# Self-attention on one Trainium2 core: neighbouring key tiles weighed together, in another order within a chunk

## The chip, the cores and the metric

The kernel runs on 1 core of one Trainium2 chip. The metric is the device time of one execution in microseconds, as the median of several runs.

## The reference

Two layers run one after the other on x of 2 x 2048 x 512. The first is a causal cross-attention with a feed-forward; the second has a causal self-attention, a cross-attention with 77 keys and a feed-forward. The change lies in the causal self-attention of the second layer:

```python
def _attend(q, k, v, causal):
    scale = HD ** (-0.5)
    scores = jnp.einsum('bhqd,bhkd->bhqk', q, k) * scale
    if causal:
        sq, sk = (scores.shape[-2], scores.shape[-1])
        mask = jnp.tril(jnp.ones((sq, sk), bool))
        scores = jnp.where(mask, scores, -jnp.inf)
    w = jax.nn.softmax(scores, axis=-1)
    out = jnp.einsum('bhqk,bhkd->bhqd', w, v)
...
qkv = _lin(h, attn_qkv_w, attn_qkv_b)
q, k, v = jnp.split(qkv, 3, axis=-1)
a = _attend(_heads(q), _heads(k), _heads(v), causal=True)
```

There are 16 heads of 32 features, two sequences of 2048 tokens, and 512 features.

## The kernel before

`stage_self` computes this self-attention. Its work falls into 8 groups (w): 2 sequences times 4 groups of four heads. Each group has 4 chunks (q) of 512 queries. Chunk q needs the key tiles of 128 keys up to its own end, so it has 4(q+1) of them: 4q in front of the diagonal, and 4 diagonal ones, which cover 512, 384, 256 and 128 queries. One key tile of one chunk is a **unit**; a group has 4 + 8 + 12 + 16 = 40 units, the stage 320. An **index** below is a unit's place in its chunk, from 0.

For a unit the engines do this:

- TensorE writes the scores of the four heads (`score`, L1152), one matmul per head, into three PSUM banks used in turn (`SC` = 3).
- ScalarE takes the exponential of each (`exp`, L1093) into one of six buffers of `sa_pt` in SBUF (`PT` = 6). The row maximum was put into the query operand beforehand, as a 97th row.
- GpSimd zeroes the masked triangle of a diagonal unit (`cut_unit`, L986).
- TensorE multiplies the four heads by the values (`weigh`, L1170): each head uses 32 columns of the array, and the four heads run side by side. For the softmax's denominator it does the same again with a matrix of ones (L1179), or GpSimd adds the unit into `sa_acc` (`add_unit`, L1003, two halves), in which case one more such product closes the chunk (L1186). The units that GpSimd adds are the **summed** ones, 2, 5 and 7 of them in chunks 1, 2 and 3.

The row maxima of the chunks to come are found at the same time. An **item** (`run_item`, L1140) is a score matmul with queries and keys exchanged, 128 queries by up to 512 keys, into three other PSUM banks (`MP` = 3), and VectorE reduces it to a maximum (L1046, or L1049 with the mask added). A group has 160 items and four transposes of the maxima (L1128).

The order on TensorE is written out by a planner, ahead of time. A **step** is the four scores of one unit. `planned` gives each step a number of items, in proportion to `unit_cost`, a table of estimated nanoseconds; `parts` spreads them over the four scores. After the second score of step g, unit g - 2 is weighed:

```python
for h, lot in enumerate(parts(g)):
    score(g, h)
    for i in lot:
        run_item(i)
    if h == 1 and g >= 2:
        weigh(g - 2)
```

Within a chunk, `order_of` puts the units as q tiles in front of the diagonal, then one diagonal tile, four times over.

When a chunk is done, ScalarE copies its output and its denominator out of PSUM (`leave_out` L1099, `leave_den` L1105), behind the third and the fourth exponential of the next chunk's index 1. SyncE's queue issues the loads and stores, placed by step number: the row of maxima (`put_row`) in the step that holds its item, the queries of a later chunk at index 1, the denominator's three transfers at indices 2, 5 and 6, and the store of the output at index 8 (counted on into the chunk after, where there are fewer). GpSimd follows the unit order: the add of a unit, its cut, and at index 7 the multiplication of the output (L1008).

Of the kernel before, what the change touches and what calls it, by code (L numbers as in the profile page):

```python
# [32 lines left out]
CH = 512  # L33
NCH = TOK // CH
TT = CH // P
# [687 lines left out]
def stage_self(nc, st, c, block, banks, mem, entry, v_in, att_out):  # L723
# [3 lines left out]
    STACK = 3 * DH  # L727
    PT, QR, MP, SC, AR, SR = 6, 4, 3, 3, 2, 3
    LAG, MARGIN, EARLY = 6, 2, 10
    SUMMED = {1: (1, 1, 0, 0), 2: (2, 2, 1, 0), 3: (2, 2, 2, 1)}  # L730

    def order_of(q):
        out = []
        for d in range(TT):
            out += [d * q + i for i in range(q)] + [q * TT + d]
        return out

    UNITS = [(w, q, k) for w in range(NW) for q in range(NQ) for k in order_of(q)]
    CHUNKS = [(w, q) for w in range(NW) for q in range(NQ)]
    first_unit = {}  # L740
# [4 lines left out]
    unit_at = {unit: g for g, unit in enumerate(UNITS)}  # L745
# [4 lines left out]
    def is_diagonal(q, k):  # L750
        return k >= q * TT

    def start_of(q, k):
        return max(0, k - q * TT) * P

    def summed_of(q):
        off = [k for k in order_of(q) if not is_diagonal(q, k)]
        return [k for i, k in enumerate(off) if i % q < SUMMED[q][i // q]]

    adds = []  # L760
    add_reading = {}
    for w, q in CHUNKS:
        ks_ = summed_of(q)
        for j in range(1, len(ks_)):
            if j == 1:
                add_reading[unit_at[w, q, ks_[0]]] = len(adds)
            add_reading[unit_at[w, q, ks_[j]]] = len(adds)
            adds.append((w, q, ks_[0] if j == 1 else None, ks_[j], j == len(ks_) - 1))
    last_add = {(w, q): n for n, (w, q, _, _, last) in enumerate(adds) if last}
    sums = [(w, q) for w, q in CHUNKS if q > 0]  # L770
    sum_number = {wq: n for n, wq in enumerate(sums)}
# [17 lines left out]
    def item_cost(i):  # L789
        if items[i][0] == "row":  # L790
            return 300
        _, w, q, h, t, block_ = items[i]
        return width_of(q, t, block_) + 150

    def unit_cost(g):
        w, q, k = UNITS[g]
        width = (CH - start_of(q, k)) / CH
        return 950 * width + 1200 * width + (860 * width if k not in summed_of(q) else 0)

    def planned():  # L800
        before = row_at[0, 0] + 1 + EARLY
# [26 lines left out]
    def parts(g):  # L828
        todo = STEPS[g]
        return [todo[len(todo) * h // HG:len(todo) * (h + 1) // HG] for h in range(HG)]  # L830
# [16 lines left out]
    out = banks[:, 6, :]  # L847
# [273 lines left out]
    def _(pe):  # L1121
# [22 lines left out]
        def score(g, h):  # L1144
            w, q, k = UNITS[g]
            n, u, start = chunk_of(w, q), w % 2, start_of(q, k)
            if h == 0 and k == q * TT and w < 2:
                pe.wait_ge(minus_set, w * NQ + q + 1)
            if h == 0 and g == first_unit[w, q]:
                pe.wait_ge(row_loaded[n % 2], (n // 2 + 1) * 16)  # L1150
            wait(pe, exp_done, g * HG + h + 1 - SC)
            pe.matmul(sc[:, (g * HG + h) % SC, start:CH], ks[u][k // TT][0:STACK + 1, h, k % TT * P:k % TT * P + P],  # L1152
                      qs[n % QR][0:STACK + 1, h, start:CH], start=True, stop=True).then_inc(scored, 1)
# [39 lines left out]
        for g in range(len(UNITS)):  # L1193
            for h, lot in enumerate(parts(g)):
                score(g, h)
                for i in lot:
                    run_item(i)
                if h == 1 and g >= 2:
                    weigh(g - 2)
        for g in range(len(UNITS) - 2, len(UNITS)):  # L1200
            weigh(g)
        pe.wait_ge(item_read, len(items))
        pe.wait_ge(out_left, len(CHUNKS))
        pe.wait_ge(den_left, len(CHUNKS))
# [1300 lines left out]
```

## Time and profile before

| | |
|---|---|
| median of 3 runs | 3623.35 us (3623.16 to 3624.28) |
| the profiled execution's own time | 3624.9 us |
| its span, first to last instruction | 3623.2 us |
| mean granted TensorE clock | 0.992 |
| TensorE matmul / weight load busy | 3527.7 / 2605.6 us |
| VectorE / ScalarE / GpSimd busy | 1918.0 / 1445.2 / 1195.1 us |
| self-attention's part, first unit's score to last weighing | 1337 to 2434 us |

Matmuls are pipelined, so that their recorded durations overlap; what one costs is the distance from its start to the next start. Where the engine does something else in between, or waits, this distance grows.

### The profile page before, as it was taken

What the parts mean: (1) busy time and instruction counts of PE and PEld (TensorE: products, weight loads), DVE (VectorE), ACT (ScalarE), POOL (GpSimd) and SP (SyncE); (2) the same over time, 40 slices, a digit from 0 to 9 for tenths busy, and PEclk for the clock granted to TensorE, in tenths of its full rate; (3) what the DMA queues carried; (4) which work ended last, traced back from release to release, by engine and by line L of the source; (5) the groups of instructions that cost most, each with busy time, mean ns of one, the idle gap of its engine ahead of it and who ended that gap; (6) DMA issues with size and microseconds to landing.
All of it is one profiled execution on the core that took longest, in us unless ns stands there. A gap on an engine that the chain in (4) does not pass through costs nothing.

```text
span 3623.2 us, 56391 instructions
## 1 busy us (share of the span) xinstructions
PE 3527.7 (97%) x21224; PEld 2605.6 (72%) x21224; DVE 1918.0 (53%) x3933; ACT 1445.2 (40%) x2688; POOL 1195.1 (33%) x921
## 2 busy tenths in 40 slices
PE   8998999999999999999999999999999999999999
PEld 7987888888878864545445545447888888888887
DVE  6996333333322247666666666657777743333332
ACT  5786111111122215555555555555555641111111
POOL 3566200000121114454454454465555460000000
PEclk9999999999999979999999999999999999999999
DMA  3444211111235563213313313222223141110110
GB/s 117 133 129 131 67 47 47 47 47 47 76 125 190 189 181 83 74 49 92 76 46 92 77 45 92 57 71 60 79 71 92 61 143 35 35 35 35 35 43 15
DMA packets 227365, 286.68 MB, mean 79 GB/s; under 512 B 26391, under 2 KB 110103, under 8 KB 227121
## 3 DMA queue, kind: packets, MB, share of 16 engines
q1 hardware_dynamic: 224768, 280.50, 25.8%
q10 hardware_dynamic: 2352, 2.88, 0.3%
q8 instruction: 158, 2.59, 0.3%
q14 instruction: 87, 0.70, 0.1%
HBM read 173.49 MB, written 109.31 MB: 78 GB/s over the span
## 4 chain that ended last, share of the span: by engine, by line
PE 49%; issue 5%; POOL 5%; DVE 3%; ACT 1%; POOLq 0%; DVEq 0%; ACTq 0%
PE b_banks L1152 9%; PE b_banks L1170 8%; PE b_banks L1140 7%; PE b_banks L80 7%; PE b_banks L82 7%; PE b_banks L81 7%; PE b_banks L1179 4%; POOL b_e L1625 1%; DVE b_sa_part_max L1046 1%; POOL b_y L1621 1%; POOL b_x_lo L1598 1%; POOL b_res L1607 1%; PE b_banks L1186 1%; ACT b_sa_pt L1093 0%; DVE b_sa_scrap L1049 0%
## 5 line engine op out<-in xcount | busy, mean ns | idle before, releaser
L1093 ACT ACTIVATE b_sa_pt<-b_banks 128x512 f32<-128x512 f32 (+3 forms) x1280 | 607.9, 537 | 477.3 <-PE b_banks L1152 471.6
L1046 DVE TENSOR_REDUCE b_sa_part_max<-b_banks 128x1 f32<-128x512 f32 x768 | 482.2, 682 | 155.7 <-PE b_banks L1140 155.0
L1152 PE MATMUL b_banks<-early_sa_q,early_sa_k 97*128 97x512 f32 (+3 forms) x1280 | 490.8, 402 | 6.0 <-ACT b_sa_pt L1093 5.7
L1140 PE MATMUL b_banks<-early_sa_k,early_sa_q 96*128 96x512 f32 (+3 forms) x1280 | 475.9, 391 | 12.2 <-DVE b_sa_ones L1032 4.7
L1152 PEld LDWEIGHTS b_banks<-early_sa_q,early_sa_k 97*128 97x128 f32 x1280 | 238.7, 190 | 294.6 <-ACT b_sa_pt L1093 150.4
L1049 DVE CUSTOM_DVE_ANT_0 b_sa_scrap<-b_banks,b_sa_mask_row 128x128 bf16<-128x128 f32 (+3 forms) x512 | 235.0, 486 | 173.7 <-PE b_banks L1140 169.9
L1140 PEld LDWEIGHTS b_banks<-early_sa_k,early_sa_q 96*128 96x128 f32 x1280 | 247.5, 194 | 104.2 <-DVE b_sa_part_max L1046 48.9
L336 ACT ACTIVATE b_ff_act_out<-b_banks,cols 128x512 f32<-128x512 f32 x128 | 88.3, 690 | 567.1 <-PE b_banks L82 567.1
L342 DVE CAST b_ff_h_hi<-b_ff_act_out 128x512 fp32r<-128x512 f32 x128 | 77.8, 608 | 446.3 <-ACT b_ff_act_out L336 446.3
L336 ACT ACTIVATE a_ff_act_out<-a_banks,cols 128x512 f32<-128x512 f32 x128 | 88.3, 690 | 558.5 <-PE a_banks L82 558.5
L1003 POOL TENSOR_TENSOR b_sa_acc<-b_sa_acc,b_sa_pt 128x1024 f32<-128x1024 f32 x128 | 304.1, 2399 | 19.8 <-ACT b_sa_pt L1093 19.1
L342 DVE CAST a_ff_h_hi<-a_ff_act_out 128x512 fp32r<-128x512 f32 x128 | 71.4, 558 | 441.9 <-ACT a_ff_act_out L336 441.9
L1170 PE MATMUL b_banks<-b_sa_pt,b_sa_v 128*32 128x512 f32 (+3 forms) x2560 | 300.9, 542 | 0.0
L986 POOL TENSOR_SCALAR_AFFINE_SELECT b_sa_pt<-b_sa_pt 128x512 f32<-128x512 f32 x128 | 81.5, 637 | 459.2 <-ACT b_sa_pt L1093 458.7
L80 PE MATMUL a_banks<-a_ff_w_hi,a_ff_h_hi 128*128 128x512 f32 x576 | 224.8, 390 | 0.0
L82 PE MATMUL a_banks<-a_ff_w_hi,a_ff_h_lo 128*128 128x512 f32 x576 | 224.2, 389 | 0.0
L81 PE MATMUL a_banks<-a_ff_w_lo,a_ff_h_hi 128*128 128x512 f32 x576 | 224.1, 389 | 0.0
L80 PE MATMUL a_banks<-a_ff_x_hi,a_ff_w_hi 128*128 128x512 f32 x512 | 200.4, 391 | 0.0
L81 PE MATMUL a_banks<-a_ff_x_lo,a_ff_w_hi 128*128 128x512 f32 x512 | 199.8, 390 | 0.0
L82 PE MATMUL a_banks<-a_ff_x_hi,a_ff_w_lo 128*128 128x512 f32 x512 | 199.7, 390 | 0.0
L80 PE MATMUL b_banks<-b_ff_x_hi,b_ff_w_hi 128*128 128x512 f32 x512 | 199.6, 390 | 0.0
L80 PE MATMUL b_banks<-b_ff_w_hi,b_ff_h_hi 128*128 128x512 f32 x512 | 199.3, 389 | 0.0
(241 smaller groups left out, 7730.0 us busy)
## 6 DMA issues: line engine op xcount, KB each, us to landing
early_sa_k<-qk SPq DMA_DIRECT2D x96, 256.0 KB, 4.3
early_sa_q<-qk SPq DMA_DIRECT2D x93, 256.0 KB, 4.6
a_ff_raw<-norm_t SPq DMA_DIRECT2D x64, 256.0 KB, 5.1
qk<-a_ff_w_hi SPq DMA_DIRECT2D x12, 1024.0 KB, 4.2
qk<-a_ff_w_lo SPq DMA_DIRECT2D x12, 1024.0 KB, 6.5
a_x_raw<-in_x_t SPq DMA_DIRECT2D x32, 256.0 KB, 3.7
a_res<-in_x SPq DMA_DIRECT2D x32, 256.0 KB, 3.6
y_a<-a_normed SPq DMA_DIRECT2D x32, 256.0 KB, 2.1
```

The lines of the kernel that those rows point to most:

```text
L80: pe.matmul(out, w_hi, x_hi, start=start, stop=False)
L81: pe.matmul(out, w_hi, x_lo, start=False, stop=False)
L82: return pe.matmul(out, w_lo, x_hi, start=False, stop=stop)
L336: act.activation(self.act_out[:, j % 2, :], self.up[:, j % 2, :], ACT.Gelu, bias=self.b1[:, j:j + 1]).then_inc(self.gelu_done, 1)
L342: dve.tensor_copy(self.h_hi[:, j % 4, :], self.act_out[:, j % 2, :]).then_inc(self.hi_done, 1)
L1003: pool.tensor_tensor(acc[slot][:, hs, :], before, pt[:, g % PT, hs, :], ALU.add).then_inc(added, 1)
L1046: dve.tensor_reduce(found, mp[:, i % MP, 0:width], AX_X, ALU.max).then_inc(item_read, 1)
L1049: dve.tensor_tensor_reduce(scrap[:, i % SR, 0:width], mp[:, i % MP, 0:width], mask_row[:, CH - width:CH], 1.0, MASKED, ALU.add, ALU.max, f ...
L1093: act.activation(pt[:, g % PT, h, start:CH], sc[:, (g * HG + h) % SC, start:CH], ACT.Exp, scale=SCALE).then_inc(exp_done, 1)
L1140: pe.matmul(mp[:, i % MP, 0:width], qs[n % QR][0:STACK, h, t * P:t * P + P], ks[u][block_][0:STACK, h, 0:width], start=True, stop=True).th ...
L1152: pe.matmul(sc[:, (g * HG + h) % SC, start:CH], ks[u][k // TT][0:STACK + 1, h, k % TT * P:k % TT * P + P], qs[n % QR][0:STACK + 1, h, star ...
L1170: last = pe.matmul(out[part, start:CH], v[u][:, k, part], pt[:, g % PT, h, start:CH], start=first, stop=final)
```

## The change

The order in a chunk is now a table of **lots**. A letter or digit stands for one unit: `s` a summed unit in front of the diagonal, `p` another one in front of it, a digit a diagonal unit (0 is the one with 512 queries). A lot of two units is weighed in one go, two steps after its second unit; a lot of one unit as before. Each chunk keeps its number of summed units. The planner's costs are put to the step that weighs, with 300 for each lot.

```diff
-    SUMMED = {1: (1, 1, 0, 0), 2: (2, 2, 1, 0), 3: (2, 2, 2, 1)}
+    LOTS = {0: ("0", "1", "23"),
+            1: ("ss", "0", "p", "1", "p", "23"),
+            2: ("ss", "p", "ss", "0", "p", "s2", "p", "13"),
+            3: ("ss", "p", "ss", "p", "0", "ss", "p", "p", "s2", "p", "13")}
+
+    def lots_of(q):
+
+        off = iter(range(q * TT))
+        return [[(q * TT + int(name), False) if name.isdigit() else (next(off), name == "s") for name in lot]
+                for lot in LOTS[q]]
 
     def order_of(q):
-        out = []
-        for d in range(TT):
-            out += [d * q + i for i in range(q)] + [q * TT + d]
-        return out
+        return [k for lot in lots_of(q) for k, _ in lot]
...
+    weigh_at = {}
+    for w, q in CHUNKS:
+        for lot in lots_of(q):
+            lot = [unit_at[w, q, k] for k, _ in lot]
+            weigh_at[lot[-1] + 2] = lot
...
     def unit_cost(g):
         w, q, k = UNITS[g]
-        width = (CH - start_of(q, k)) / CH
-        return 950 * width + 1200 * width + (860 * width if k not in summed_of(q) else 0)
+        lot = [UNITS[u] for u in weigh_at.get(g, [])]
+        return 950 * (CH - start_of(q, k)) / CH + (300 if lot else 0) + sum(
+            (860 if k in summed_of(q) else 1720) * (CH - start_of(q, k)) / CH for w, q, k in lot)
...
-                if h == 1 and g >= 2:
-                    weigh(g - 2)
-        for g in range(len(UNITS) - 2, len(UNITS)):
-            weigh(g)
+                if h == 1:
+                    for unit in weigh_at.get(g, []):
+                        weigh(unit)
+        for g in range(len(UNITS), len(UNITS) + 2):
+            for unit in weigh_at.get(g, []):
+                weigh(unit)
```

What it moves on TensorE shows at the start of chunk 2 of a group. Before, behind the weighing that closes chunk 1 (L1152 is a score, L1140 an item, L1170 the product with the values; the numbers in the tiles' names tell buffers apart, and x2 is two alike in a row):

```order
L1186 MATMUL b_banks<-b_sa_acc_10579,b_sa_ones 32x512 x4
L1152 MATMUL b_banks<-early_sa_q_59,early_sa_k_49 128x512
L1140 MATMUL b_banks<-early_sa_k_52,early_sa_q_60 128x128
L1152 MATMUL b_banks<-early_sa_q_59,early_sa_k_49 128x512
L1140 MATMUL b_banks<-early_sa_k_52,early_sa_q_60 128x256
L1140 MATMUL b_banks<-early_sa_k_52,early_sa_q_60 128x384
L1152 MATMUL b_banks<-early_sa_q_59,early_sa_k_51 128x512
L1140 MATMUL b_banks<-early_sa_k_52,early_sa_q_60 128x512
L1152 MATMUL b_banks<-early_sa_q_59,early_sa_k_51 128x512
L1140 MATMUL b_banks<-early_sa_k_49,early_sa_q_60 128x512
L1170 MATMUL b_banks<-b_sa_pt,b_sa_v_10576 32x512 x4
```

The same place in the changed program, where scores are L1164, items L1152 and the product with the values L1182:

```order
L1164 MATMUL b_banks<-early_sa_q_59,early_sa_k_49 128x512
L1152 MATMUL b_banks<-early_sa_k_49,early_sa_q_60 128x512 x2
L1164 MATMUL b_banks<-early_sa_q_59,early_sa_k_49 128x512 x2
L1152 MATMUL b_banks<-early_sa_k_49,early_sa_q_60 128x512
L1164 MATMUL b_banks<-early_sa_q_59,early_sa_k_49 128x512 x2
L1152 MATMUL b_banks<-early_sa_k_49,early_sa_q_60 128x512
L1164 MATMUL b_banks<-early_sa_q_59,early_sa_k_49 128x512
L1152 MATMUL b_banks<-early_sa_k_50,early_sa_q_60 128x512
L1164 MATMUL b_banks<-early_sa_q_59,early_sa_k_49 128x512
L1152 MATMUL b_banks<-early_sa_k_50,early_sa_q_60 128x512
L1182 MATMUL b_banks<-b_sa_pt,b_sa_v_10576 32x512 x8
```

Four scores stood between two weighings before; now eight do (one score and one item of the stretch stand ahead of the piece shown), with seven items among them, and the weighing behind them has eight products where it had four.

The stretch behind that weighing, with the next one (L1191 is the product with the ones), is a short one, of four scores; it holds six items:

```order
L1164 MATMUL b_banks<-early_sa_q_59,early_sa_k_49 128x512
L1152 MATMUL b_banks<-early_sa_k_50,early_sa_q_60 128x512
L1164 MATMUL b_banks<-early_sa_q_59,early_sa_k_49 128x512
L1152 MATMUL b_banks<-early_sa_k_50,early_sa_q_60 128x512
L1152 MATMUL b_banks<-early_sa_k_51,early_sa_q_60 128x512
L1164 MATMUL b_banks<-early_sa_q_59,early_sa_k_50 128x512
L1152 MATMUL b_banks<-early_sa_k_51,early_sa_q_60 128x512
L1164 MATMUL b_banks<-early_sa_q_59,early_sa_k_50 128x512
L1152 MATMUL b_banks<-early_sa_k_51,early_sa_q_60 128x512 x2
L1182 MATMUL b_banks<-b_sa_pt,b_sa_v_10576 32x512 x4
L1191 MATMUL b_banks<-b_sa_pt,b_sa_ones 32x512 x4
```

Before, every stretch of this chunk held four scores, and two to six items with them, four or five as a rule.

## Rows read from the trace of the kernel before

**Rows 1.** The page, busy time of each engine over the whole span.

```profile
PE 3527.7 (97%) x21224; PEld 2605.6 (72%) x21224; DVE 1918.0 (53%) x3933; ACT 1445.2 (40%) x2688; POOL 1195.1 (33%) x921
```

**Rows 2.** Busy time by stretch: the self-attention (length, PE, PEld, DVE, ACT, POOL, clock).

```profile
1337.00:2434.00 1097.00, 1080.71 (x6976) 537.16 (x6974) 731.89 (x1850) 630.38 (x1344) 538.64 (x336) 0.99 0.28 70
```

**Rows 3.** Groups by line and shape, same stretch (busy us, mean ns; idle before).

```profile
L1003 POOL TENSOR_TENSOR b_sa_acc<-b_sa_acc,b_sa_pt 128x1024 f32<-128x1024 f32 x128 | 304.1, 2399 | 19.8 <-ACT b_sa_pt L1093 19.1
...
L986 POOL TENSOR_SCALAR_AFFINE_SELECT b_sa_pt<-b_sa_pt 128x512 f32<-128x512 f32 x128 | 81.5, 637 | 459.2 <-ACT b_sa_pt L1093 458.7
```

**Rows 4.** Waits in the same stretch (waiter, releaser: us, times, longest).

```profile
PEld b_banks L1152 <- ACT b_sa_pt L1093: 150.4, 236, 0.8
...
PEld b_banks L1140 <- DVE b_sa_part_max L1046: 46.5, 135, 0.6
```

**Rows 5.** Timeline of PE (start, length): the first score of groups 3 and 4.

```profile
1761.25 0.40 PE L1152 MATMUL b_banks<-early_sa_q,early_sa_k 97*128 97x512 f32 x1
...
1896.42 0.39 PE L1152 MATMUL b_banks<-early_sa_q,early_sa_k 97*128 97x512 f32 x1
```

**Rows 6.** Timeline of PE around the weighing of a unit that isn't summed.

```profile
2208.48 0.40 PE L1140 MATMUL b_banks<-early_sa_k,early_sa_q 96*128 96x512 f32 x1
2208.82 1.06 PE L1170 MATMUL b_banks<-b_sa_pt,b_sa_v 128*32 128x512 f32 x8
2209.70 1.04 PE L1179 MATMUL b_banks<-b_sa_pt,b_sa_ones 128*32 128x512 f32 x8
2210.67 0.50 PE L1152 MATMUL b_banks<-early_sa_q,early_sa_k 97*128 97x512 f32 x1
2211.01 0.40 PE L1140 MATMUL b_banks<-early_sa_k,early_sa_q 96*128 96x512 f32 x1
...
2212.41 0.39 PE L1140 MATMUL b_banks<-early_sa_k,early_sa_q 96*128 96x512 f32 x1
```

**Rows 7.** Timeline of PE: index 1 of chunk 3, whose weighing is of a summed unit.

```profile
2214.16 0.50 PE L1152 MATMUL b_banks<-early_sa_q,early_sa_k 97*128 97x512 f32 x1
2214.50 0.23 PE L1140 MATMUL b_banks<-early_sa_k,early_sa_q 96*128 96x128 f32 x1
2214.57 0.44 PE L1152 MATMUL b_banks<-early_sa_q,early_sa_k 97*128 97x512 f32 x1
...
2216.18 1.06 PE L1170 MATMUL b_banks<-b_sa_pt,b_sa_v 128*32 128x512 f32 x8
2217.17 0.50 PE L1152 MATMUL b_banks<-early_sa_q,early_sa_k 97*128 97x512 f32 x1
```

**Rows 8.** Timeline of ACT in the same place, with the two copies.

```profile
2214.70 0.60 ACT L1093 ACTIVATE b_sa_pt<-b_banks 128x512 f32<-128x512 f32 x1 [1.37 <-PE b_banks L1152]
2215.20 0.58 ACT L1099 COPY b_sa_att<-b_banks 128x512 f32<-128x512 f32 x1
2215.66 0.62 ACT L1093 ACTIVATE b_sa_pt<-b_banks 128x512 f32<-128x512 f32 x1
2216.15 0.61 ACT L1105 COPY b_sa_total<-b_banks 128x512 f32<-128x512 f32 x1
2216.61 2.18 ACT L1093 ACTIVATE b_sa_pt<-b_banks 128x512 f32<-128x512 f32 x4
```

**Rows 9.** Timeline of DVE and PEld where an item waits for a bank.

```profile
1789.23 0.69 DVE L1046 TENSOR_REDUCE b_sa_part_max<-b_banks 128x1 f32<-128x512 f32 x1 [1.26 <-PE b_banks L1140]
...
1789.98 0.19 PEld L1140 LDWEIGHTS b_banks<-early_sa_k,early_sa_q 96*128 96x128 f32 x1 [0.47 <-DVE b_sa_part_max L1046]
...
1790.04 2.46 DVE L1046 TENSOR_REDUCE b_sa_part_max<-b_banks 128x1 f32<-128x512 f32 x4
```

**Rows 10.** Timelines of PE and ACT in the last chunk, which has no items.

```profile
2398.14 0.98 PE L1152 MATMUL b_banks<-early_sa_q,early_sa_k 97*128 97x512 f32 x3
2399.33 0.50 PE L1152 MATMUL b_banks<-early_sa_q,early_sa_k 97*128 97x512 f32 x1 [0.21 <-ACT b_sa_pt L1093]
...
2398.68 2.07 ACT L1093 ACTIVATE b_sa_pt<-b_banks 128x512 f32<-128x512 f32 x4 [1.41 <-PE b_banks L1152]
```

More of the change, by code:

```diff
@@ L756, in summed_of @@
     def summed_of(q):
-        off = [k for k in order_of(q) if not is_diagonal(q, k)]
-        return [k for i, k in enumerate(off) if i % q < SUMMED[q][i // q]]
+        return [k for lot in lots_of(q) for k, summed in lot if summed]
+    weigh_at = {}
[3 more added lines that the diff above has]
+            weigh_at[lot[-1] + 2] = lot
     adds = []
```

## The prediction

> **What bounds the kernel now.** I read the page first: TensorE is busy 97% of the span, every other engine at most 53% [rows 1]. The change touches only the self-attention, so the next view is busy time by stretch: there PE is busy 1080.7 of 1097.0 us at a clock of 0.99, while DVE has 732, ACT 630 and POOL 539 us [rows 2]. The time is TensorE's, but a busy PE can hide waits, since its matmuls overlap; what counts is the distance from one start to the next. A group of heads takes 1896.42 - 1761.25 = 135.2 us [rows 5], eight of them the stage.
>
> The timeline gives the prices. Matmuls of 512 columns follow each other at 0.23 to 0.24 us (six in a row from 2211.01 to 2212.41), of 128 columns at 0.07 [rows 6, 7]; in sums I write 0.235; for 384 and 256 I take 0.18 and 0.12, an estimate by columns. Weighing a unit that isn't summed (eight products with the values, eight with the ones) takes 2210.67 - 2208.82 = 1.85 us, a summed one 2217.17 - 2216.18 = 0.99 [rows 6, 7]. So four heads side by side cost 0.86, and each weighing a further 0.13 once. Going in costs 2208.82 - 2208.48 = 0.34 in place of 0.235, and the first score behind has 0.34 to the next matmul in place of 0.235 [rows 6]. **Each visit to the narrow columns thus costs 0.13 + 0.105 + 0.105 = 0.34 us**, however many units it weighs.
>
> What is left are waits for banks. The view of waits puts 150.4 us of the weight loader's idle time at scores that ACT releases and 46.5 at items that DVE releases [rows 4]; these include time hidden under running matmuls, so I take the stall from a budget. One group has 112 scores and 112 items of 512 columns, and 16 each of 384, 256 and 128: 224 x 0.235 + 32 x (0.18 + 0.12 + 0.07) = 64.5 us. Its weighings are 34 unit widths of values, 20 of ones and 3 closing sums: 57 x 0.86 = 49.0. With 40 x 0.34 = 13.6 this is 127.1, and 8.1 us of stalls are left per group. The last digits are open: with 0.233 for 0.235 (1.40 / 6) and 0.85 for 0.86 it is 9.1. I take the middle, **8.6 us of stalls**.
>
> **The change, part by part.**
>
> *Fewer visits.* Chunks have 3, 6, 8 and 11 lots where they had 4, 8, 12 and 16 units: 28 visits, not 40. That is 12 x 0.34 = 4.1 us per group, 33 us in all, all of it on TensorE's path. The counts of scores, items, summed units and products stay. A second unit in a lot is taken to pay nothing, as the products with the ones pay nothing behind those with the values: 2208.82 to 2209.70 is 0.88 for four heads [rows 6]. Upper bound of the gain: 33 us; lower bound, if the second unit pays the 0.13 again: 96 x 0.21 = 20 us.
>
> *Twelve stretches of eight scores per group.* A step in front of which no lot is due has no weighing, so eight scores stand between two weighings. All four in the middle are full. I keep a ledger per stretch, with three rules. ACT: behind a weighing the exponential starts 0.54 after its score (2214.16, 2214.70), and the next ones follow at 0.49: four take 2.07 with the last 0.60 [rows 7, 8, 10]. With three banks a score waits for the third exponential before it to end, and starts 0.05 later: 2398.68 + 0.60 + 0.05 = 2399.33 [rows 10]. DVE: a reduction follows at 0.60 (four in 2.46, the last 0.68), and an item starts 0.06 after the end of the third read before it: 1789.23 + 0.69 + 0.06 = 1789.98 [rows 9]. A matmul that had to wait takes 0.1 more to the next. Without copies the eighth score can't start before 0.54 + 4 x 0.48 + 0.65 = 3.1 us after the first; with seven items between, TensorE itself needs 0.34 + 13 x 0.235 = 3.4, with few and narrow ones 2.7. The nine such stretches come to 0.3 to 0.9 each, **4.1 us**, most where half the scores are narrow and items are few or narrow (0.9 at the end of chunk 2).
>
> *The chunk's two copies fall into a stretch of eight.* They stand on ACT behind the third and fourth exponential of index 1, as before. Each moves the next exponential by 0.46 to 0.5: starts at 2214.70, 2215.20, 2215.66, 2216.15, 2216.61 [rows 8]. Now the weighing at 2216.18 [rows 7] comes right behind, and ACT catches up under it. In chunks 1 to 3 of the change, eight scores run through. The ledger for chunk 2 (order shown above), from the score's start: exponentials at 0.54, 1.50, 2.45, 2.93, 3.41; so the fifth score waits to 1.50 + 0.62 + 0.05 = 2.17 (TensorE is there at 1.98), the sixth to 3.10 (there at 2.4), the eighth is at 4.14, one more item follows, and the weighing starts at 4.72. Undisturbed it would be 0.1 + 15 x 0.235 + 0.1 = 3.7. That is 1.0 us; with narrow items in chunk 3 and chunk 1 it is 1.55 and 1.35: **3.9 us per group**.
>
> *More items in the short stretches.* The planner moves items to steps that weigh. Six items with four scores: the sixth can't start before 0.38 + 2 x 0.60 + 0.69 + 0.06 = 2.3 us after the first, TensorE is there at 8 x 0.235 = 1.9; with what follows a wait, 0.54 us for full scores, 0.77 to 1.06 where two scores are narrow. Over the 16 short stretches this gives 0.8, 0.2 in chunk 0; 0.86, 0.77, 0.89, 0.27 in chunk 1; 0.54, 0.54, 1.06, 0 in chunk 2; 0.2, 0, 0.2, 0, 0.4, 0.2 in chunk 3: **6.9 us**.
>
> *What gets better beside it.* Before, the 14 summed weighings of 0.99 left ACT and DVE undrained (three exponentials need 1.4, three reductions 1.8). The ledger for the change starts drained, since its weighings take 1.4 us or more; this is in its numbers.
>
> *Free of cost, and what covers them.* GpSimd: an add takes 2 x 2.40, a cut 0.64 [rows 3]. The tightest cut is chunk 2's index 5, behind the adds of 3 and 4. From the start of step 3, the exponentials of its unit end at about 5.0, the adds at 12.2, the cut at 12.8; its weighing is due at 15.4. The margin is 2.6 us; if it were gone, TensorE would stand, and everything behind it. SyncE: two rows of maxima are moved by one step (chunk 2's to index 4 of chunk 1, the next group's to index 3 of chunk 3), still at least three steps ahead of their use. The denominator's transfers and the store keep their index; the two steps after index 1 now take longer, not less. The last chunk has no items; there ACT sets the pace of both orders, and fewer visits and longer stretches nearly cancel.
>
> **The sum** per group: -4.1 + (4.1 + 3.9 + 6.9 = 14.9) - 8.6 = +2.2 us; with 9.1 for today's stalls it is +1.7, and since the ledger writes 0.235 where 0.233 would do, I take the lower one. Times eight: +14 us. The profiled execution took 3624.9 us (its span is 3623.2), so the changed one would take 3639; the median of the runs is 1.5 below it, hence **3637 us**.
>
> The bounds: if all ledger stalls are a third too small, the 14.9 becomes 19.9 and the time 3677; if a third too large, 9.9 and 3597. Both ends are unlikely for the whole, since the waits in [rows 9, 10] come out of these rules to 0.01 us.
>
> A rule speaks against the change too. ACT needs 0.49 us per score, TensorE 0.235 [rows 6, 10], and only items and weighings cover the difference. The Trainium skill, TensorEngine Tiling (Array Packing), section PSUM Bottleneck, says that tiling speeds up the matmuls but not the emptying of PSUM, which may become the bottleneck. The rows of the last chunk agree: a score waited 0.21 there. By the rule alone, the items would cover nothing; this is the third rival.
>
> **The rivals.**
>
> 1. *The visits decide (other side).* ACT and DVE come out of each weighing drained, and reading stalls in short stretches stay near what four or five items cost now. Then short stretches have some 3 us in place of 6.9, the total is 11.0: -4.1 + 11.0 - 8.6 = -1.7 per group, 3610 us. It decides if a six-item stretch loses under 0.25 us. For it: 135 of the waits on DVE now average 0.34 us with much hidden [rows 4]. Against it: the bank rule is exact there [rows 9]. 0.15.
> 2. *Balance.* Copies and short stretches (10.8) both a quarter cheaper than the ledger: 14.9 - 2.7 = 12.2, and -4.1 + 12.2 - 8.6 = -0.5 per group, 3619 us; an eighth cheaper, 13.5, gives +0.8 and 3630. The ledger's narrow lengths are estimates, which speaks for it; [rows 8 to 10] speak against. 0.25.
> 3. *ACT alone paces all twelve long stretches*, as in the last chunk: each loses 3.1 - 8 x 0.235 = 1.2, 14.4, and 2.9 for the copies is 17.3, against 8.0 in the ledger: 9.3 more per group, 3711 us. Items stand in nearly all of them; 0.02.
> 4. *The cut is late.* If adds take two steps longer than paced, 16 weighings wait 1 to 2 us: 3637 + 24 = 3661. POOL is only half busy [rows 2]. 0.05.
> 5. *The second unit of a lot pays the visit again*, so the edit saves 20 us only: 3650. 0.03.
>
> The forecast has 0.5.
>
> **How the numbers follow.** A measurement here can tell some 0.2% (7 us) from no change. Slower by more: forecast nearly whole, with rivals 3 to 5, 0.6. Within: rival 2, 0.25. Faster by more: rival 1, 0.15. The range takes in rival 1's end and most of 5: 3610 to 3654.
>
> **What would show it.** Visits: 96 fewer starts of L1170's groups, each 0.34. Copies: in the changed trace the sixth score behind a chunk's index 1 starts about 0.9 us after the fifth, released by ACT. Short stretches: VectorE as releaser of items, one or two per stretch of six. PEld's idle time on ACT above 150 us and on DVE above 47. The forecast is wrong if a group takes under 135 us, or if the start at index 5 of chunk 2 waits for POOL.

## The result, and the profile after

The changed kernel takes **3666.57 us** (median of 4 runs, 3663.87 to 3669.14) where the kernel before takes 3623.82 beside it: the ratio is 1.0117, with an interval of 1.0101 to 1.0133. It is 42.7 us slower; 3637.0 was forecast, with a range to 3654. The span of the profiled execution is 3664.7 us, 41.5 above that of before.

The page of the changed kernel, busy time of each engine, beside [rows 1]:

```profile
PE 3547.4 (97%) x21224; PEld 2603.3 (71%) x21224; DVE 1923.3 (52%) x3933; ACT 1439.0 (39%) x2688; POOL 1195.9 (33%) x921
```

Nothing was added: every engine issues what it issued before. PE has 20 us more of busy time all the same: a matmul behind a wait is recorded as longer (0.50 us where its neighbours have 0.40, in the rows below), and so is one at a lower clock. Busy time by stretch, the self-attention (length, PE, PEld, DVE, ACT, POOL, clock, DMA share, GB/s), beside [rows 2]:

```profile
1338.00:2475.00 1137.00, 1099.41 (x6975) 534.62 (x6974) 734.50 (x1850) 624.10 (x1343) 538.99 (x336) 0.99 0.27 68
```

Nearly all of the difference lies in this stage, 1137 us in place of 1097; its first score also starts 0.8 us later (1337.7 for 1336.9). The waits of the weight loader there (waiter, releaser: us, times, longest), beside [rows 4]:

```profile
PEld b_banks L1164 <- ACT b_sa_pt L1105: 115.9, 326, 0.8
...
PEld b_banks L1152 <- DVE b_sa_part_max L1058: 65.2, 199, 0.6
...
PEld b_banks L1152 <- DVE b_sa_part_max L1061: 19.3, 74, 0.7
```

L1164 is a score and L1152 an item. Idle time of scores on ACT fell from 150.4 to 115.9 us, and that of items on DVE (L1058) rose from 46.5 to 65.2. Neither tells the cost: the loader's idle time is mostly hidden under running matmuls. What does is the distance between starts. The first scores of groups 3 and 4 on PE's timeline, beside [rows 5], with the narrow matmuls ahead of one:

```profile
1780.09 0.33 PE L1164 MATMUL b_banks<-early_sa_q,early_sa_k 97*128 97x128 f32 x1
1780.25 0.28 PE L1152 MATMUL b_banks<-early_sa_k,early_sa_q 96*128 96x128 f32 x1
1780.37 0.27 PE L1164 MATMUL b_banks<-early_sa_q,early_sa_k 97*128 97x128 f32 x1
1780.48 0.34 PE L1152 MATMUL b_banks<-early_sa_k,early_sa_q 96*128 96x256 f32 x1
1780.65 0.64 PE L1164 MATMUL b_banks<-early_sa_q,early_sa_k 97*128 97x512 f32 x2
...
1920.76 0.64 PE L1164 MATMUL b_banks<-early_sa_q,early_sa_k 97*128 97x512 f32 x2
```

A group takes 1920.76 - 1780.65 = 140.1 us, before 135.2. Groups 1 to 6 each cost 4.9 more, group 0 costs 8.8 (162.75 for 153.95) and group 7, whose last chunk has no items, 2.4 (134.25 for 131.86); 0.8 comes ahead of the first score: 6 x 4.9 + 8.8 + 2.4 + 0.8 = 41.4, all but 0.1 of the difference of the spans.

**Where it goes within a group.** I took every stretch of group 3 between two weighings in both traces, and took from its length what its matmuls need undisturbed: 0.2335, 0.177, 0.118 and 0.061 us for 512, 384, 256 and 128 columns (as they stand in both traces where nothing waits), and 0.19 for leaving and entering the narrow columns. The rest is called its stall. A long stretch holds eight scores, a short one four:

```
us per group                         before    after    forecast for after
weighings, and undisturbed matmuls   125.91   121.97    4.1 less than before
nine long stretches, no copy            -       5.87    4.1
three long stretches with copies        -       4.38    3.9  (1.35, 1.0, 1.55)
sixteen short stretches                 -       7.92    6.9
the forty (short) stretches of before  9.27      -      9.1 (for before)
total                                135.2    140.1
```

The visits bring what was forecast, 3.94. Stalls rise from 9.27 to 18.15. The stretch in chunk 2 whose course the prediction told, on PE's timeline (start, length):

```profile
1830.18 0.50 PE L1164 MATMUL b_banks<-early_sa_q,early_sa_k 97*128 97x512 f32 x1
...
1832.35 0.50 PE L1164 MATMUL b_banks<-early_sa_q,early_sa_k 97*128 97x512 f32 x1
1833.33 0.50 PE L1164 MATMUL b_banks<-early_sa_q,early_sa_k 97*128 97x512 f32 x1 [0.48 <-ACT b_sa_pt L1105]
...
1834.40 0.41 PE L1164 MATMUL b_banks<-early_sa_q,early_sa_k 97*128 97x512 f32 x1
...
1834.96 1.92 PE L1182 MATMUL b_banks<-b_sa_pt,b_sa_v 128*32 128x512 f32 x16
1836.82 0.50 PE L1164 MATMUL b_banks<-early_sa_q,early_sa_k 97*128 97x512 f32 x1
```

and the same stretch on ACT's, beside [rows 8]:

```profile
1830.72 0.60 ACT L1105 ACTIVATE b_sa_pt<-b_banks 128x512 f32<-128x512 f32 x1 [2.32 <-PE b_banks L1164]
1831.21 0.58 ACT L1111 COPY b_sa_att<-b_banks 128x512 f32<-128x512 f32 x1
1831.68 0.61 ACT L1105 ACTIVATE b_sa_pt<-b_banks 128x512 f32<-128x512 f32 x1
1832.16 0.61 ACT L1117 COPY b_sa_total<-b_banks 128x512 f32<-128x512 f32 x1
1832.63 3.09 ACT L1105 ACTIVATE b_sa_pt<-b_banks 128x512 f32<-128x512 f32 x6
```

From the first score, the fifth starts at 2.17, the sixth at 3.15, the eighth at 4.22 and the weighing at 4.78 (forecast 2.17, 3.10, 4.14, 4.72). The second copy ends at 1832.77; the exponential behind it ends at 1833.27, and the sixth score starts 0.06 later. The pair of units is weighed in 1836.82 - 1834.96 = 1.86 us, what two summed units would cost without a second visit.

The short stretch right behind it, on the timelines of PE, DVE and PEld:

```profile
1837.15 0.40 PE L1152 MATMUL b_banks<-early_sa_k,early_sa_q 96*128 96x512 f32 x1
...
1838.93 1.10 PE L1152 MATMUL b_banks<-early_sa_k,early_sa_q 96*128 96x512 f32 x2
1839.97 1.07 PE L1182 MATMUL b_banks<-b_sa_pt,b_sa_v 128*32 128x512 f32 x8
```

```profile
1837.59 3.68 DVE L1058 TENSOR_REDUCE b_sa_part_max<-b_banks 128x1 f32<-128x512 f32 x6 [1.61 <-PE b_banks L1152]
```

```profile
1838.34 0.19 PEld L1152 LDWEIGHTS b_banks<-early_sa_k,early_sa_q 96*128 96x128 f32 x1 [0.28 <-DVE b_sa_part_max L1058]
...
1838.93 0.19 PEld L1152 LDWEIGHTS b_banks<-early_sa_k,early_sa_q 96*128 96x128 f32 x1 [0.30 <-DVE b_sa_part_max L1058]
1839.53 0.19 PEld L1152 LDWEIGHTS b_banks<-early_sa_k,early_sa_q 96*128 96x128 f32 x1 [0.41 <-DVE b_sa_part_max L1058]
```

Items four, five and six start 0.59 to 0.60 apart, at DVE's pace: 1837.59 + 0.69 + 0.06 = 1838.34, and so on. The stretch takes 3.15 us where 10 x 0.2335 + 0.19 = 2.53 would do, a stall of 0.62; 0.54 was forecast.

**Most of group 0's extra 3.9 us is the clock.** PE's timeline in its chunk 3, the stretch with copies:

```profile
1453.02 0.50 PE L1164 MATMUL b_banks<-early_sa_q,early_sa_k 97*128 97x512 f32 x1 [0.24 <-ACT b_sa_pt L1105]
1454.00 0.50 PE L1164 MATMUL b_banks<-early_sa_q,early_sa_k 97*128 97x512 f32 x1 [0.48 <-ACT b_sa_pt L1105]
...
1455.80 3.26 PE L1182 MATMUL b_banks<-b_sa_pt,b_sa_v 128*32 128x512 f32 x16
1458.99 0.50 PE L1164 MATMUL b_banks<-early_sa_q,early_sa_k 97*128 97x512 f32 x1
```

and two stretches of busy time by windows (columns as above), with the granted clock third from the end:

```profile
1432.00:1434.00 2.00, 2.00 (x12) 0.40 (x8) 0.17 (x2) 0.00 (x0) 0.68 (x1) 0.50 0.25 93
...
1456.00:1458.00 2.00, 2.00 (x12) 0.40 (x9) 0.19 (x1) 0.40 (x1) 1.46 (x1) 0.50 0.04 6
```

The weighing behind two late scores takes 1458.99 - 1455.80 = 3.19 us in place of 1.86, at a clock of 0.50, which is 1.2 GHz. The other dip lies behind five items that started 0.60 apart, released by DVE, and makes of 1.85 us one of 3.40. Together they cost 1.33 + 1.55 = 2.9 of the 3.9; the rest was not traced. In the trace of before, no stretch of 10 us in the stage is under 0.97 once the first 30 us are over. The late scores alone don't make the dip: the same stretch in groups 1 to 6 has the same two waits, and the clock stays at 1.00. In group 3:

```profile
1874.97 0.50 PE L1164 MATMUL b_banks<-early_sa_q,early_sa_k 97*128 97x512 f32 x1 [0.24 <-ACT b_sa_pt L1105]
1875.95 0.50 PE L1164 MATMUL b_banks<-early_sa_q,early_sa_k 97*128 97x512 f32 x1 [0.48 <-ACT b_sa_pt L1105]
...
1877.48 1.92 PE L1182 MATMUL b_banks<-b_sa_pt,b_sa_v 128*32 128x512 f32 x16
```

Why the clock fell in group 0 and not there stays open. The Trainium skill, TensorE: Matmul & The Clock Gate, section A second HAM failure mode: psum-queue depth-cycling, tells of a kernel whose short idle times between groups of matmuls, with PSUM banks in rotation, sent the clock back and forth; the two dips of group 0 agree with it, and groups 1 to 6, at the stretch just shown, do not.

### The profile page after: what moved, and what is told of

The parts are those of the page before. It is cut to its first block, busy times and chain, and to the rows that moved or that the text cites. A ratio compares the mean times of both kernels' runs of the same rounds, so it can differ in the third digit from the quotient of the medians.

```text
span 3664.7 us, 56391 instructions
## 1 busy us (share of the span) xinstructions
PE 3547.4 (97%) x21224; PEld 2603.3 (71%) x21224; DVE 1923.3 (52%) x3933; ACT 1439.0 (39%) x2688; POOL 1195.9 (33%) x921
## 4 chain that ended last, share of the span: by engine, by line
PE 45%; issue 6%; POOL 5%; DVE 4%; ACT 3%; ACTq 0%; POOLq 0%; DVEq 0%
PE b_banks L1182 7%; PE b_banks L80 7%; PE b_banks L1164 7%; PE b_banks L82 7%; PE b_banks L81 7%; PE b_banks L1152 6%; PE b_banks L1191 4%; DVE b_sa_part_max L1058 2%; ACT b_sa_pt L1105 2%; POOL b_e L1639 1%; POOL b_y L1635 1%; POOL b_x_lo L1612 1%; POOL b_res L1621 1%; POOL b_sa_acc L1015 1%; ACT b_sa_total L1117 0%
## 5 line engine op out<-in xcount | busy, mean ns | idle before, releaser
L1058 DVE TENSOR_REDUCE b_sa_part_max<-b_banks 128x1 f32<-128x512 f32 x768 | 483.1, 682 | 188.8 <-PE b_banks L1152 187.9
L1164 PE MATMUL b_banks<-early_sa_q,early_sa_k 97*128 97x512 f32 (+3 forms) x1280 | 489.7, 404 | 25.3 <-ACT b_sa_pt L1105 22.5
L1152 PE MATMUL b_banks<-early_sa_k,early_sa_q 96*128 96x512 f32 (+3 forms) x1280 | 470.7, 400 | 17.2 <-DVE b_sa_ones L1044 4.7
L1164 PEld LDWEIGHTS b_banks<-early_sa_q,early_sa_k 97*128 97x128 f32 x1280 | 240.6, 189 | 302.7 <-issue 168.1
L1152 PEld LDWEIGHTS b_banks<-early_sa_k,early_sa_q 96*128 96x128 f32 x1280 | 245.3, 194 | 115.8 <-DVE b_sa_part_max L1058 67.6
L1182 PE MATMUL b_banks<-b_sa_pt,b_sa_v 128*32 128x512 f32 (+3 forms) x2560 | 289.1, 542 | 0.0
```

Source lines behind the costliest of these rows:

```text
L1058: dve.tensor_reduce(found, mp[:, i % MP, 0:width], AX_X, ALU.max).then_inc(item_read, 1)
L1152: pe.matmul(mp[:, i % MP, 0:width], qs[n % QR][0:STACK, h, t * P:t * P + P], ks[u][block_][0:STACK, h, 0:width], start=True, stop=True).th ...
L1182: last = pe.matmul(out[part, start:CH], v[u][:, k, part], pt[:, g % PT, h, start:CH], start=first, stop=final)
```

## The experiments

My theory after the result (stalls): the lots save 3.9 us of visits per group and lose 8.9 to waits for banks in long stretches and short ones. Its rivals were the order of the units, a wait of another engine, and a floor that no distribution of the items can beat. Each ratio is to the kernel before on the same chip (3624.46 us for the first four, 3623.38 for the next four, 3625.04 for the last three).

**The order alone.** Every unit is weighed by itself, in the new order.

```diff
-            lot = [unit_at[w, q, k] for k, _ in lot]
-            weigh_at[lot[-1] + 2] = lot
+            for k, _ in lot:
+                weigh_at[unit_at[w, q, k] + 2] = [unit_at[w, q, k]]
```

> The new order of units, but each unit is weighed by itself, two steps behind its own scores, as before the change. Theory S (eight scores between weighings and items crowded into the other steps make TensorE wait for PSUM banks; the order does nothing): no stretch of eight is left, so the stalls go back to about 9 us per group and the visits to 40: 3615 to 3632 us. Rival O (the new order itself makes something late, such as cuts behind two adds on GpSimd, or a row of maxima): stays at 3650 us or more, with waits on GpSimd or a DMA in front of TensorE's work.

3618.64 us, 0.9985 (0.9975 to 0.9994). That is within the 3615 to 3632 expected. The order costs nothing and may bring some 5 us; its group 3 has 8.6 us of stalls. So all of the loss, and a little more, comes with the lots. (With the weighings, the planner's costs go back to every step too, so this run doesn't part the joining from the crowding of items; the runs with even items do.)

**The denominator's copy later.** Its copy, and the chain of GpSimd, DVE and SyncE behind it, fall two steps later except ahead of a chunk 0.

```diff
+    den_at = {g + (2 if CHUNKS[n + 1][1] else 0): n for g, n in left_at.items()}
...
-            if g in left_at:
-                fold_den(left_at[g])
+            if g in den_at:
+                fold_den(den_at[g])
```

> The changed kernel, but where the next chunk has stretches of eight, ScalarE copies the denominator two steps later, behind the next weighing, and all that hangs on it (fold, inversion, spread, multiplication, store) moves by two steps. 24 copies of 0.48 us leave a stretch of eight. Theory S: the stall of these 24 stretches falls by 0.3 to 0.5 us each, 7 to 12 us in all: 3655 to 3660 us. Rival C (the copies hang on nothing that TensorE waits for, only the number of scores counts): 3664 to 3669 us. Rival O: no change either.

3654.39 us, 1.0078 (1.0062 to 1.0095): 12 us less than the changed kernel, and just under the 3655 to 3660 expected. ACT's timeline in the stretch of chunk 2:

```profile
1820.48 0.60 ACT L1106 ACTIVATE b_sa_pt<-b_banks 128x512 f32<-128x512 f32 x1 [2.34 <-PE b_banks L1165]
1820.97 0.58 ACT L1112 COPY b_sa_att<-b_banks 128x512 f32<-128x512 f32 x1
1821.44 3.55 ACT L1106 ACTIVATE b_sa_pt<-b_banks 128x512 f32<-128x512 f32 x7
```

One copy is left, and the weighing starts 4.30 us after the first score in place of 4.78. The three stretches stall 1.03, 0.60 and 1.28 in place of 1.52, 1.09 and 1.77: one copy of 0.48 costs 0.49 in each, so 1.47 per group and 12 in all. Nothing in a long stretch covers it. The Trainium skill, TensorEngine Tiling (Array Packing), section PSUM Bottleneck, advises emptying PSUM with ScalarE and VectorE both. Here a copy taken out of ScalarE's queue in such a stretch gave back 0.49 us; no run moved one to VectorE.

**Items spread evenly**, with the change's lots and with the kernel before.

```diff
     def unit_cost(g):
...
+        return 2000
```

> The changed kernel with one constant as the cost of every step in the planner, so that each step gets about four items, whether it weighs or not. Lots and order stay. Theory S: long stretches then have eight items or so, which cover the ScalarE time of eight scores (3.1 us) with 3.9 us of TensorE's own work, and short ones have four to five, which VectorE can read: stalls per group fall from 18 to 8 to 11 us, the 33 us of saved visits show, and the time falls to 3580 to 3610 us, below the kernel before. Rival O, or a rival by which a second unit in a lot costs as much as a visit: 3640 us or more.

> The kernel before with the same constant cost of every step. Theory S: its stretches of five and six items behind weighings become four to five, so that its stalls of 9 us per group fall by 1 to 3 us: 3600 to 3618 us. If the planner's costs matter only where stretches are long, it stays at 3620 to 3627 us.

With the lots 3638.11 us, 1.0036 (1.0023 to 1.0048), so 28 less than the changed kernel, but above the 3580 to 3610 that I expected. Before, even: 3618.53, 0.9983 (0.9974 to 0.9993), just over the upper edge of 3600 to 3618. The short stretches fell from 7.9 to 3.55 us per group, as expected, but the twelve long ones went from 10.25 to 11.15, though they now hold 6 to 11 items. In the three with copies more items did fill the wait: they take 5.11, 4.79 and 4.85 us, nearly as in the changed kernel with fewer items (5.10, 4.78, 4.73), so that their stalls fall from 4.38 to 3.7. The stalls of the other nine rise from 5.9 to 7.4. In the longest of them (group 3, 1819.72, eleven items, 5.50 us) ACT idles 0.57 us, and six items wait for DVE; so there the crowding of items has only moved.

**Paced items and the late copy.** A step that weighs counts 2000, one that doesn't 1500; the copy is late.

```diff
+        return 2000 if weigh_at.get(g) else 1500
```

> The changed kernel's lots and order, the denominator's copy two steps later as in the run with the late copy, and a planner whose step costs 2000 where it weighs and 1500 where it does not, so that long stretches hold six to eight items and short ones mostly four to five. Theory S: per group about 3.5 us of stalls in the 16 short stretches, as with even items, and 0.5 to 0.6 us in each long one, with 0.4 more where the output's copy stands: 3.5 + 7 + 1.5 = 12 us, against 9.3 before the change, with 3.9 us of visits saved: 3610 to 3622 us. Rival F (a long stretch has a floor of about 3.8 us whatever it holds, plus crowding that even items do not cure): 3625 us or more.

3629.23 us, 1.0016 (1.0006 to 1.0026): the theory that pacing would win (3610 to 3622) missed, the floor (3625 or more) held. Stalls are 7.86 in long stretches and 5.67 in short ones, 13.5 in all; less 3.9 for visits, that is today's level. The floor shows in the long stretches that hold eight scores of 512 columns and no copy. Two of them take 3.80 to 3.81 us, though the matmuls of one would need 3.58 and those of the other 3.11. It is ACT's: the eighth score can't start before the fifth exponential has ended, 0.54 + 4 x 0.48 + 0.65 = 3.1 us after the first score, and the eighth, an item and the way into the narrow columns follow.

**Only full summed units in pairs, with a narrow diagonal unit behind each pair**, so that half of the scores of a long stretch are narrow and the copies fall into a short one. The new table in place of the change's:

```diff
...
+    LOTS = {0: ("0", "1", "2", "3"),
+            1: ("p", "ss", "3", "0", "p", "1", "2"),
+            2: ("p", "ss", "2", "ss", "3", "0", "s", "1", "p", "p"),
+            3: ("p", "ss", "2", "ss", "3", "ss", "1", "p", "0", "p", "s", "p", "p")}
```

> Other lots: a pair is always two summed units, and the step without a weighing is that of a diagonal unit of 128, 256 or 384 queries, so that four of the eight scores of a long stretch are narrow and cost ScalarE 0.16 to 0.37 us in place of 0.48. Six pairs per group, so 34 visits, and both copies fall into a short stretch. The planner's costs stay as in the change. Theory S: 6 x 0.34 x 8 = 16 us of visits saved, long stretches nearly without ScalarE stalls, item crowding as in the run with the order alone: 3600 to 3612 us. Rival P (a pair costs what it saves, whatever stands between): 3618 us or more.

The same lots, paced at 2000 and 1000:

> The lots of the run with the narrow middle, with a planner whose step costs 2000 where it weighs and 1000 where it does not. Theory S: short stretches hold four to five items, long ones five to seven; 3 to 8 us less than with the change's costs: 3594 to 3606 us. If crowding of items is no cause, the same time as with the change's costs.

Both missed far: 3688.75 us, 1.0173 (1.0156 to 1.019), and 3687.03, 1.0178 (1.0161 to 1.0195). The rival's "3618 us or more" holds the numbers, but not the cause. The second's POOL timeline in chunk 3 of a group:

```profile
1878.38 9.41 POOL L1013 TENSOR_TENSOR b_sa_acc<-b_sa_acc,b_sa_pt 128x1024 f32<-128x1024 f32 x4
1887.74 0.63 POOL L996 TENSOR_SCALAR_AFFINE_SELECT b_sa_pt<-b_sa_pt 128x512 f32<-128x512 f32 x1
1888.35 4.73 POOL L1013 TENSOR_TENSOR b_sa_acc<-b_sa_acc,b_sa_pt 128x1024 f32<-128x1024 f32 x2
1893.05 1.27 POOL L1018 TENSOR_TENSOR b_sa_att<-b_sa_att,b_sa_total 128x512 f32<-128x512 f32 x1
1894.28 4.68 POOL L1013 TENSOR_TENSOR b_sa_acc<-b_sa_acc,b_sa_pt 128x1024 f32<-128x1024 f32 x2
1898.92 0.64 POOL L996 TENSOR_SCALAR_AFFINE_SELECT b_sa_pt<-b_sa_pt 128x512 f32<-128x512 f32 x1
```

and what PE does behind it:

```profile
1899.70 1.51 PE L1180 MATMUL b_banks<-b_sa_pt,b_sa_v 128*32 128x384 f32 x8 [3.27 <-POOL b_sa_pt L996]
1900.95 1.53 PE L1189 MATMUL b_banks<-b_sa_pt,b_sa_ones 128*32 128x384 f32 x8
1902.40 0.50 PE L1162 MATMUL b_banks<-early_sa_q,early_sa_k 97*128 97x512 f32 x1
```

The diagonal's cut (L996) stands behind the adds of three summed pairs; it ends at 1899.56, and TensorE waited 3.27 us, released by it. The weighing behind the wait takes 2.70 us in place of 3/4 x 1.85 = 1.4. Over the stage TensorE waits for cuts 9 times, 25.3 us, in the first of the two and 15 times, 31.9 us, in the second. The window of the weighing shown (columns as above) has the clock at 0.51; behind it the clock is at 1.00 again:

```profile
1899.60:1902.40 2.80, 2.70 (x16) 0.69 (x16) 0.00 (x0) 0.00 (x0) 0.00 (x0) 0.51 0.00 0
```

It doesn't always fall. In group 3 of the first of the two kernels, a wait of 2.81 us left the clock at 1.00 and the weighing at 1.43 us:

```profile
1906.98 0.85 PE L1182 MATMUL b_banks<-b_sa_pt,b_sa_v 128*32 128x384 f32 x8 [2.81 <-POOL b_sa_pt L998]
```

In groups 1 to 6 chunk 3 takes 55 to 60 us in the first of them. With 1 - clock summed over windows of 10 us, the clock costs some 27 and 31 us more than before; with the waits for cuts that makes 53 of the 65 us lost in the first and 63 of the 64 in the second, as an estimate. This is the fourth rival's mechanism, the late cut, which the change itself doesn't have.

**The pairs of summed units weighed apart**, other lots kept.

```diff
-            1: ("ss", "0", "p", "1", "p", "23"),
+            1: ("s", "s", "0", "p", "1", "p", "23"),
...
```

Chunks 2 and 3 likewise, with two and three pairs.

> The changed kernel, but every pair of two full summed units is split; the pairs with a diagonal unit stay (six per group, 34 visits), and so do six long stretches with a full middle. At the start of a chunk the pair of the chunk before still makes its second visit late, and the copies fall into a short stretch. Theory S: of the 18 us of stalls per group 12 to 13 are left, and half of the saved visits: 3624 to 3638 us. Rival D (the diagonal pairs do the harm, by late cuts): 3650 us or more.

3630.54 us, 1.0018 (1.0009 to 1.0028), as expected. Six long stretches stall 4.46 and 28 short ones 7.78, 12.25 in all, where the changed kernel has 18.15. So six lots taken apart cost 6 x 0.34 = 2.0 us per group in visits and give back 5.9 in stalls, 3.9 net or 31 us in all, where 36 were measured. The pairs of full units, joined, are the dear ones, and among them those with copies: their three stretches held 4.4 of the 5.9, the other three 1.5.

**The adds spread out**, against the second of the two kernels that were late (lots of chunks 0 to 2 and the pace of 2000 and 1000 kept).

```diff
-            3: ("p", "ss", "2", "ss", "3", "ss", "1", "p", "0", "p", "s", "p", "p")}
+            3: ("p", "ss", "2", "0", "ss", "3", "p", "s", "p", "ss", "1", "p", "p")}
```

> The run with the narrow middle and the paced items, but in chunk 3 the seven summed units are spread out (p ss 2 0 ss 3 p s p ss 1 p p in place of p ss 2 ss 3 ss 1 p 0 p s p p). Theory G (in the two runs with the narrow middle GpSimd came late: six units added in a row, 4.7 us each, so the weighing of chunk 3's diagonal units waited up to 3.4 us for the cut and the granted clock fell behind it): that wait goes, each chunk 3 falls from 56 to 59 us to 50 to 52 us, and the time to 3608 to 3624 us. Rival P (the pairs cost it): 3660 us or more.

Chunk 3 takes 51.3 to 51.6 us in groups 1 to 6, within what was expected, so the adds in front of the cut were what made it late. The time, 3636.23, 1.003 (1.0018 to 1.0042), missed 3608 to 3624: a group takes 135.5 us, 0.3 more than before the change (2.0 us of visits saved, 2.3 more of stalls), and the last one 138.5 where it had 131.9, with its last 42 us at a clock of 0.92:

```profile
2400.00:2442.00 42.00, 36.89 (x230) 13.38 (x222) 20.35 (x13) 23.59 (x49) 32.26 (x17) 0.92 0.24 73
```

**The order alone, with even items:**

> The new order with each unit weighed by itself, as in the run with the order alone, and one constant as the cost of every step. Both edits alone gave 6 us less than the kernel before. If they act on different stalls: 3610 to 3616 us. If on the same ones: 3616 to 3620 us.

3616.44 us, 0.9976 (0.9966 to 0.9987), on the border of the two expectations, with 8.35 us of stalls per group. It has the lowest time of all kernels here, 0.24% under before, and weighs each unit by itself; its interval overlaps those of its two parents.

**Four banks for scores, two for items**, with the change's lots.

```diff
-    PT, QR, MP, SC, AR, SR = 6, 4, 3, 3, 2, 3
+    PT, QR, MP, SC, AR, SR = 6, 4, 2, 4, 2, 3
```

> The changed kernel with four PSUM banks for scores and two for items, in place of three and three. Theory S: in a stretch of eight full scores the last one waits for an exponential one earlier, so the stall on ScalarE falls by up to 0.48 us, but an item then waits for the second read before it: the sixth item of a short stretch starts 0.6 us later. ScalarE's part of TensorE's waits falls (from some 115 us of the weight loader's idle time to under 80), VectorE's rises (from 85 to over 150), and the time rises to 3680 to 3740 us. If banks are not what TensorE waits for, the time stays within 10 us of 3665.

3770.52 us, 1.0397 (1.0381 to 1.0412), more than any expectation. Its waits (window of the stage):

```profile
PEld b_banks L1152 <- DVE b_sa_part_max L1058: 189.9, 421, 0.8
...
PEld b_banks L1152 <- DVE b_sa_part_max L1061: 77.2, 188, 0.8
...
PEld b_banks L1164 <- ACT b_sa_pt L1105: 39.0, 89, 0.8
```

Scores wait for ACT 39.0 us where they waited 115.9, items for DVE 267 where they waited 84.5. Copy stretches stall 1.72, 0.96 and 1.27, in sum 0.4 less; short ones 16.9 in place of 7.92, and the nine long ones without copies 9.0 in place of 5.87. So the third bank of the items is worth more than a fourth one of the scores. In the copy stretches the eighth score does start 0.36 to 0.50 earlier, but most of their stall stays; how much of that is ACT's time and how much items that wait for two banks was not taken apart. Ten weighings after the stage's first 25 us ran at a clock under 0.6; with 1 - clock summed over windows of 10 us, 23 us more than before of the 145 come from that. How the rest splits between the banks and the new plan of waits was not taken apart.

## Why the prediction was wrong in size and right in sign

*The visits*: 4.1 forecast, 3.94 measured; the second unit of a lot pays no visit (1.86 us for two). Rivals 1 and 5 fall: the saving is whole, and doesn't decide.

*The copies*: the course was right to 0.08 us, the three stretches cost 1.52, 1.09 and 1.77, so 4.4 for 3.9. The late copy confirms price and place.

*The nine other long stretches*: **this is the step that failed, the term that was mis-sized most**, 5.9 for 4.1; each stalls 0.48 to 0.98, where 0.3 to 0.9 was written. *The short stretches* are the second: 7.9 for 6.9. By chunks they stall 0.90, 0.26; 0.90, 0.85, 0.74, 0.35; 0.62, 0.62, 0.80, 0.55; 0.15, 0.08, 0.15, 0.01, 0.58, 0.29, so that the largest single miss is the last of chunk 2, 0.55 for a forecast of 0. *Today's stalls*: 9.3 for 9.1, with the cheaper spacings; the middle value 8.6 was too low. The net of all is 4.94 - 1.7 = 3.2 us more per group, 26 in eight; group 0, mostly by its dips, adds 3.9, 0.8 comes ahead of the first score, and group 7, cheaper by 2.5, takes some back. That is the missing 28 of the span.

Part of what made the ledger too cheap is in the rows. Here are the first score of that last short stretch of chunk 2 on PE's timeline, of 384 columns, and the exponentials on ACT's:

```profile
1863.15 0.44 PE L1164 MATMUL b_banks<-early_sa_q,early_sa_k 97*128 97x384 f32 x1
...
1864.23 0.33 PE L1164 MATMUL b_banks<-early_sa_q,early_sa_k 97*128 97x128 f32 x1 [0.17 <-ACT b_sa_pt L1105]
```

```profile
1863.69 1.21 ACT L1105 ACTIVATE b_sa_pt<-b_banks 128x384 f32<-128x384 f32 x4 [1.81 <-PE b_banks L1164]
```

The first starts 0.54 after its score and ends at 1864.18, and the fourth score waits for it and starts at 1864.23, where TensorE could have started it at 1863.90. The 0 forecast for this stretch doesn't follow from the prediction's own rule of 0.54, by which the wait is there. In a long stretch, the eighth score of the one that starts at 1883.57 (eight full scores, seven items):

```profile
1886.82 0.43 PE L1164 MATMUL b_banks<-early_sa_q,early_sa_k 97*128 97x512 f32 x1
```

That is 3.25 after the first, where the rule gave 3.1: the exponential that it waits for ends at 1886.69, and the score starts 0.13 behind it, not 0.05. A reduction starts 0.44 after its item of 512 columns (1837.15 to 1837.59), where I wrote 0.38. And narrow matmuls side by side stand 0.11 to 0.12 apart (1780.25, 1780.37, 1780.48) with no releaser named, where 0.07 between wide ones was carried over; the pairs of diagonal units put narrow beside narrow. Apart from the missing wait each is under 0.2 us, but there are 28 stretches in each of eight groups; how the missing 3.3 us of a group's stalls divide among these was not measured apart. I had no row of a long stretch, so the fit to [rows 9, 10], which hold full tiles, proved less than I took it for: the ledger's 14.9 were 18.15 measured, a fifth more.

*The rivals.* Balance (2) named the same terms with the error the other way. ACT pacing all long stretches (3) gave 3711, 44 us too much: a floor of 3.8 us per stretch exists, but items fill most of it. The late cut (4) isn't there: no weighing of the stage waits for POOL. Exponentials wait for GpSimd's adds eight times, 19.4 us in all, once per group, but ACT would have been idle for most of each anyway, for want of a score: the exponential behind each of them starts 0.60 after its own score (1872.75 and 1873.35 in group 3) in place of 0.54, so that such a wait costs at most some 0.06 us. The sums of rivals 1 and 2 take 8.6 for today's stalls where the forecast took 9.1, and so stand some 4 us too high beside it. The last chunk, in which both orders were to cost about the same, took 51.3 us for 50.5.

*The signs named.* Right: the sixth score 0.98 after the fifth, released by ACT; DVE as releaser, three items in a stretch of six (I had said one or two); idle on DVE above 47 (65.2); a group not under 135; index 5 of chunk 2 not waiting for POOL. Wrong: the loader's idle time on ACT, 115.9 where above 150 was to come. The idle times of this view lie partly under running matmuls, and their sum fell by 35 us for scores while stalls rose; it was no measure of them.

## What to carry to other kernels

Two pieces of work joined to save the switch between them also join the demand on whatever empties the banks: before it, work out how long the emptying engine needs for the longer stretch, with everything else in its queue (here two copies), and compare with the switch saved (0.34 us). Work that is planned around the switches moves with them: the items crowded behind the remaining weighings made up some 28 of the 43 us lost, and spread evenly they left a loss of 14. Where a forecast is the small difference of sums ten times its size, the per-instruction latencies of the narrow tiles need rows of their own, and the range should be that of the sums: a third on the stalls gave 3597 to 3677, which holds the result, and the range stated was narrower. What came out lowest here, by a quarter of a per cent, was the new order with evenly spread items and without the joining.

## What the runs showed of the hardware

- **The clock can fall behind short waits inside a busy stage.** A wait of 3.27 us for GpSimd was followed by a weighing of 2.70 us at a granted clock of 0.51 in place of 1.4 us; items 0.60 apart for some 3 us were followed by one of 3.40 in place of 1.85. So a wait can cost itself and up to 1.6 us more. It needn't: a wait of 2.81 us was followed by a weighing of 1.43 at 1.00, and the two late scores ahead of one of group 0's dips stand in groups 1 to 6 with the clock at 1.00.
- **Latency behind a matmul, from its start to the start of its reader:** behind 512 columns 0.54 us for the first exponential of a stretch and 0.44 for a reduction. It is shorter behind narrow ones: 0.36 (1866.57 to 1866.93) and 0.26 behind 128 columns, as medians over the stage. Neighbours of 128 columns stood 0.11 to 0.12 us apart, where one between two wide ones took 0.06 to 0.07.
- **Eight scores of 512 columns on three banks have a floor** of 3.80 to 3.85 us to their weighing, set by 0.48 us per exponential: with six to eight items among them, stretches whose matmuls need 3.11, 3.35 and 3.58 us all came to it. With the same 3.58 us of matmuls and the items crowded in front, one took 4.08.
